# A two-layer gated cross-attention and expert kernel: sync-queue order at the start, one root moved ahead of a split, four PSUM banks at the end

**Profile.** One profiled execution on the slowest core, in us unless ns is written; L12 is line 12 of the kernel. 1 busy time (PEld: TensorE's weight loads), 2 busy tenths in 40 slices (PEclk: granted clock), 3 DMA queues, 4 the chain that ended last, 5 costly groups with the idle time before them and its releaser, 6 DMA issues.

```text
span 925.1 us, 17722 instructions
## 1 busy us (share of the span) xinstructions
PE 875.1 (95%) x5854; PEld 798.2 (86%) x5854; DVE 537.8 (58%) x1143; ACT 429.7 (46%) x938; POOL 276.5 (30%) x319
## 2 busy tenths in 40 slices
PE   8899899999969999997899999999999999999996
PEld 6677678999957778785888899999999999999985
DVE  5467665555568786658344464655647363636556
ACT  3445555777746555543134362534536261625340
POOL 6233332777765334124554002010010202020100
PEclk9899999999979999999899999999999999999998
DMA  8143124477620000011311342322322231423152
GB/s 302 24 142 120 61 100 153 151 225 226 192 72 6 7 5 5 6 48 34 107 61 41 103 126 72 108 72 91 89 67 74 85 113 50 132 65 108 42 182 91
DMA packets 74838, 86.94 MB, mean 94 GB/s; under 512 B 31188, under 2 KB 46962, under 8 KB 74668
## 3 DMA queue, kind: packets, MB, share of 16 engines
q1 hardware_dynamic: 70956, 79.86, 28.3%
q0 software_dynamic: 3552, 6.55, 2.1%
q10 hardware_dynamic: 288, 0.01, 0.0%
HBM read 64.08 MB, written 23.63 MB: 95 GB/s over the span
## 4 chain that ended last, share of the span: by engine, by line
PE 83%; DVE 5%; SPq 4%; ACT 2%; issue 2%; DMA 2%; POOL 1%; ACTq 0%; DVEq 0%; POOLq 0%
PE score L267 13%; PE score L269 13%; PE score L268 13%; PE bank_p L267 7%; PE bank_p L268 7%; PE bank_p L269 7%; PE bank L581 5%; PE score L561 4%; PE bank_p L572 3%; SPq L328 3%; PE bank L601 3%; PE bank L593 2%; PE bank L522 2%; PE bank L860 1%; DVE residual L1693 1%
## 5 line engine op out<-in xcount | busy, mean ns | idle before, releaser
L1101 ACT ACTIVATE silu<-score 128x366 f32<-128x366 f32 (+1 forms) x144 | 72.6, 504 | 286.2 <-PE score L269 286.2
L1448 DVE TENSOR_TENSOR prod<-silu,score 128x366 f32<-128x366 f32 (+1 forms) x144 | 82.0, 569 | 116.2 <-ACT silu L1101 112.5
L267 PE MATMUL score<-xe_hi,w_hi 128*128 128x366 f32 x448 | 149.1, 333 | 0.0
L269 PE MATMUL score<-xe_hi,w_lo 128*128 128x366 f32 x448 | 148.1, 331 | 0.0
L268 PE MATMUL score<-xe_lo,w_hi 128*128 128x366 f32 x448 | 148.1, 331 | 0.0
L267 PE MATMUL bank_p<-w_hi,hid_hi 128*122 128x256 f32 (+1 forms) x464 | 133.7, 288 | 9.8 <-DVE residual L1530 6.3
L1926 POOL DMA_INDIRECT slots_out<-yh,home_of x42 | 40.8, 972 | 336.6 <-DVE yh L1574 336.6
L268 PE MATMUL bank_p<-w_lo,hid_hi 128*122 128x256 f32 (+1 forms) x464 | 132.0, 285 | 0.0
L269 PE MATMUL bank_p<-w_hi,hid_lo 128*122 128x256 f32 (+1 forms) x464 | 131.8, 284 | 0.0
L267 PEld LDWEIGHTS bank_p<-w_hi,hid_hi 128*122 128x122 f32 (+1 forms) x464 | 87.7, 189 | 11.3 <-DVE residual L1530 6.5
L1765 POOL TENSOR_TENSOR w_lo<-raw,w_hi 128x512 fp32r<-128x512 f32 x62 | 82.3, 1359 | 26.6 <-ACT w_hi L927 24.9
(11 more groups left out here) (195 smaller groups left out, 1756.4 us busy)
## 6 DMA issues: line engine op xcount, KB each, us to landing
raw<-w_second_d SPq DMA_DIRECT2D x108, 256.0 KB, 2.6
raw<-w_first_d SPq DMA_DIRECT2D x72, 256.0 KB, 3.5
slot_rows<-yh SPq DMA_DIRECT2D x8, 771.0 KB, 3.4
yh<-slot_rows SPq DMA_DIRECT2D x8, 674.6 KB
v_blk<-values SPq DMA_DIRECT2D x256, 5.0 KB, 2.0
slots_out<-yh SPq DMA_DIRECT2D x8, 512.0 KB, 4.6
wa<-attn_w_d SPq DMA_DIRECT2D x8, 256.0 KB, 4.6
yh<-slots_out SPq DMA_DIRECT2D x4, 512.0 KB, 7.8
```

The costliest lines, as they stand in the source:

```text
L267: nc.tensor.matmul(o, a_hi, b_hi, start=start, stop=False)
L269: return nc.tensor.matmul(o, a_lo, b_hi, start=False, stop=stop)
L1101: nc.scalar.activation(silu[0:rows_n, buf, 0:width], src, ACT.Silu).then_inc(silu_done, 1)
L1448: nc.vector.tensor_tensor(prod[0:rows_n, buf, 0:width], silu[0:rows_n, buf, 0:width], up, ALU.mult).then_inc(gu_free, 1)
```

**Timings so far.**

| what | value |
|---|---|
| median of 3 runs | 925.39 us (923.41 to 926.14) |
| the profiled execution's own time | 927.21 us |
| its span | 925.1 us |
| granted TensorE clock, mean | 0.982 of full speed |
| PE busy | 875.1 us (95%), 5854 matmuls |
| PE weight loads busy | 798.2 us (86%) |
| DVE busy | 537.8 us (58%) |
| ACT busy | 429.7 us (46%) |
| POOL busy | 276.5 us (30%) |
| chain that ended last | PE 83%, DVE 5%, SP's queue 4%, ACT 2%, issue 2%, DMA 2%, POOL 1% |

**Computes.**

```python
x = x + tanh(g_xattn[0]) * L0_xattn(layernorm(x), ctx)        # 8 batches x 256 rows, 77 keys, 16 heads of 16
x = x + tanh(g_ffn[0])   * L0_ffn(layernorm(x))               # 8 experts, each takes 32 rows of every batch, D_FF 704
x = x + tanh(g_xattn[1]) * L1_xattn(layernorm(x), ctx, ctx)
x = x + tanh(g_ffn[1])   * L1_ffn(layernorm(x))               # layernorm(g, b), top 2 of 7 experts, capacity 732, one shared expert

def L1_ffn(x):                                                # h = layernorm(x) * g + b
    out = shared(h) + sum over 2 choices of gate * expert(h)  # silu(h W1) * (h W3) @ W2, D_FF 1024
```

**Change tried.** Opening, SP: the nine weight pieces are no longer loaded ahead of `attention_loads(0)`; pieces 0 to 2, 3 to 5 and 6 to 8 are issued at the end of steps 0, 1 and 2. The key weights of layer 1 move from before the first value store to step 2, the value weights stay in step 1. The zero store to the padded keys is issued first, and its wait comes behind the first value store. The store of value group 1 moves between the two placings of step 0, that of group 2 stays between those of step 1. The zero pairs move: batch 0's into step 2, one pair in each of steps 3 to 7, and the last two pairs behind the loop. ACT waits for pieces 0 to 2 before step 2 and for 3 to 5 behind it.

Attention: POOL's `rstd2_of` comes ahead of the weight piece's subtraction (line 1791); DVE's first pass of the second norm in layer 1 becomes `centre2` and comes ahead of `max_sub(g, 3)`.

End: the four last down products go to four banks (`bank_p[0]`, `bank_p[1]`, `bank[0]`, `bank[1]`) and no longer wait for `ys_done`; the four `low2` of the last down weights move from DVE to POOL; DVE's `add_routed` begins two steps earlier.

```diff
@@ SP @@
             def values_step(layer, b, n):
                 g = b + B * layer
-                if layer == 0 and n == 2:
-                    sp.wait_ge(v_out, values_stored(0, 3))
+                early = layer == 0 and n is not None
+                if early:
+                    sp.wait_ge(v_out, values_stored(0, n + 1))
                 place_values(g, 0)
-                if layer == 0 and n == 1:
-                    store_values(0, 2)
-                    matrix(1, V).then_inc(wv_in, 16)
+                if early and n < 2:
+                    store_values(0, n + 1)
                 place_values(g, 1)
-                if layer == 0 and n == 0:
-                    store_values(0, 1)
-                    sp.wait_ge(v_out, values_stored(0, 2))
-                else:
-                    if layer == 0 and n == 1:
-                        first_pieces(layer, 0)
-                    first_pieces(layer, b)
+                if early:
+                    for m in range(3 * n, 3 * n + 3):
+                        sp.dma_start(raw[:, m, :], w_first[0, m]).then_inc(raw_in[m], 16)
+                    if n == 1:
+                        matrix(1, V).then_inc(wv_in, 16)
+                    if n == 2:
+                        sp.wait_ge(k_psum, 1)
+                        matrix(1, K).then_inc(wk_in, 16)
+                if layer == 0 and (n is None or n == 2):
+                    zero_slots(b - 2)
             def attention_loads(layer):
                 if layer == 0:
                     sp.wait_ge(zeros, 1)
-                    sp.wait_ge(k_psum, 1)
-                    matrix(1, K).then_inc(wk_in, 16)
                     sp.dma_start(v_d[:, KV:, :], yh_rows[...]).then_inc(v_pad, 16)
+                    store_values(0, 0)
                     sp.wait_ge(v_pad, 16)
-                    store_values(0, 0)
-                    sp.wait_ge(v_out, values_stored(0, 1))
...
+                if layer == 0:
+                    zero_slots(B - 2)
+                    zero_slots(B - 1)
...
-            for m in range(M0 + 3):
-                sp.dma_start(raw[:, m, :], w_first[0, m]).then_inc(raw_in[m], 16)
             attention_loads(0)
@@ PE @@
+            def last_down(j):
+                if j == 0:
+                    pe.wait_ge(yr_copied, YR_FREE + TT * E1)
+                    pe.wait_ge(xe_ready, 4 * (E1 + 1))
+                down(last_banks[j][:, 0:D], j * P, P, shared_base(EARLY) if j == 0 else None).then_inc(ys_psum, 1)
@@ DVE, attention_step @@
                 max_sub(g, 2, start)
                 if final_step:
                     normalise_out(g - 1, 1)
+                if layer == 1 and two:
+                    centre2(b - 2, g - 2)
                 max_sub(g, 3, start)
@@ DVE, end @@
             for f in range(FT):
                 shared_hidden(EARLY, f)
-                if 0 < f < 5:
-                    low2(3 * E0 + 4 * (STREAM - 1) + f - 1, f - 1, FT + f - 1)
-                if f >= 4:
-                    ...
-                    add_routed(f - 4)
+                if f >= 2:
+                    add_routed(f - 2)
-            for j, tiles in enumerate((tuple(range(4, 13)), (13,), (14,), (15,))):
-                ...
+            for t in range(FT - 2, 14):
+                add_routed(t)
+            for j in range(4):
                 dve.wait_ge(final, 13 + j)
                 shared_add(EARLY, j)
+                if j < 2:
+                    add_routed(14 + j)
@@ POOL, attention_step @@
+                if two:
+                    rstd2_of(layer, g - 2)
                 ...                                  # the weight piece's subtraction, line 1791
-                if two:
-                    rstd2_of(layer, g - 2)
@@ POOL, end @@
+            for j in range(4):
+                low2(3 * E0 + 4 * (STREAM - 1) + j, j, FT + j)
```

More of the change, by code:

```diff
@@ L198, in flamingo_program @@
                  bank_p[0][:], bank_p[1][:]]
+        last_banks = (bank_p[0], bank_p[1], bank[0], bank[1])
         x_first, x_second, x_rest, small_in, rows_in, zero_out = (
@@ L830, in shared_down @@
             def shared_down(c, j):
-                if isinstance(c, int) and c == EARLY and j == 0:
-                    pe.wait_ge(yr_copied, YR_FREE + TT * E1)
                 if not isinstance(c, int) or 4 * c + j >= 2:
@@ L847, in shared @@
                     shared_gate_up(c, f)
-                shared_down_weights(0 if not isinstance(c, int) or c < EARLY else STREAM - 1)
+                if isinstance(c, int) and c == EARLY:
+                    shared_down_weights(STREAM - 1)
+                    for j in range(4):
+                        last_down(j)
+                    return
+                shared_down_weights(0)
                 for j in range(4):
@@ L1062, in attention @@
                 if layer == 0:
-                    for m in range(M0):
+                    for m in range(3):
                         act.wait_ge(raw_in[m], 16)
                 attention_step(layer, 2, 2)
+                if layer == 0:
+                    for m in range(3, M0):
+                        act.wait_ge(raw_in[m], 16)
                 with act.Fori(3, B - 1) as b:
@@ L1267, in norm, with centre2 @@
                 normalise(lambda h: xs_row(b, h), xn, mv, rstd, rstd_done, xn_ready, g)
-            def norm2(layer, b, g, first):
-                if not first:
-                    dve.wait_ge(xn2t_psum, g)
-                if layer == 0:
-                    normalise(lambda h: xs_row(b, h), xn2, mv2, rstd2, rstd2_done, xn2_ready, g)
-                    return
+            def centre2(b, g):
+                dve.wait_ge(xn2t_psum, g)
                 if not (isinstance(b, int) and b == 0):
@@ L1282, in norm2 @@
                 last.then_inc(h_step, 1)
+            def norm2(layer, b, g, first):
+                if layer == 0:
+                    if not first:
+                        dve.wait_ge(xn2t_psum, g)
+                    normalise(lambda h: xs_row(b, h), xn2, mv2, rstd2, rstd2_done, xn2_ready, g)
+                    return
                 dve.wait_ge(rstd2_done, g + 1)
@@ L1425, in attention @@
                     norm2_stats(B - 2, g - 1, False)
+                if layer == 1:
+                    centre2(B - 2, g - 1)
                 norm2(layer, B - 2, g - 1, False)
@@ L1432, in attention @@
                     keep_logits(B - 2, bank[0])
+                    centre2(B - 1, g)
                 norm2(layer, B - 1, g, False)
@@ L1529, in shared_add @@
                 two = xs[:, 4 * c + j, :]
-                nc.vector.scalar_tensor_tensor(out=two, in0=bank_p[j % 2][:, 0:D], scalar=tanh_gate[:, 3:4], in1=two,
+                src = last_banks[j] if c == EARLY else bank_p[j % 2]
+                nc.vector.scalar_tensor_tensor(out=two, in0=src[:, 0:D], scalar=tanh_gate[:, 3:4], in1=two,
                                                op0=ALU.mult, op1=ALU.add).then_inc(ys_done, 1)
@@ L1689, in add_routed @@
             def add_routed(t):
+                if t % 4 == 0:
+                    dve.wait_ge(gathered[t // 4], 16 * 2)
                 for k in range(2):
```

11 lines of the change are left out of this document (removed).

**Effect.** The kernel now needs 2.3% less time.

The changed kernel takes 904.03 us (median of 4 runs, 903.52 to 905.3), the one before it 925.76 us beside it (923.41 to 926.8): a ratio of 0.9769, 95% interval 0.9757 to 0.9781. The profiled execution took 904.48 us, its span is 902.4 us and its mean clock 0.994. The forecast was 904.0 for the median and 905.8 for the profiled execution.

A forecast was written before the change was run, and what follows sets the result against it. PE, busy 95% of the span, was taken as the bound; gains of 5.6 + 8.4 + 1.7 + 5.7 = 21.4 us took the profiled execution from 927.2 to 905.8, the median to 904.0; range 900.5 to 910.5.

The forecast's parts named there:

- Opening, first wait: First attention's start: PE's 3.88 us wait for the first values and 3.07 us of half clock go, 6.95 gained.
- New wait at batch 1: Opening: PE waits a new 1.8 us for batch 1's values, possibly 0.5, or 3 with one stall more.
- What is late next: Opening, sync queue's later placings: new wait at batch 1, 0.2 of 0.69 left at batch 2, PE slower from step 3.
- Root ahead of the split: First attention: all five PE waits on `xn2`, 1.7 us each, go with 0.6 us of margin; gain 8.4 us.
- Rival 2: First attention: another input comes due behind the root and takes half of the 8.4 us; 908; chance 0.10.
- Second attention: First pass ahead: three looped PE waits shrink by 0.2 us, first and last go; gain 1.7, bounds 0 and 2.7.
- End: Last downs: PE's 6.26 us wait goes, DVE becomes the bound, last store costs 0.3; gain 5.7 us.
- Splits on POOL at nothing: Last chunk: a colliding DVE operation takes 0.43 us more, covered by 0.68 freed per step; priced at nothing.
- Rival 3: Last chunk: POOL's splits hold up DVE in three steps, 1.8 us late at the end; 905.8; chance 0.10.
- Rival 1: Opening: SP too late for batch 1, wait grows from 1.8 towards 3.9 us with half clock; 909; chance 0.12.
- Rival 4: Before the first expert layer: zero pairs land slowly beside weight pieces; 927 if 40 us; chance 0.02.
- Rival 5: Opening: first values still wait, padded-key store lands late, 6.9 us stay; 911; chance 0.06.

The follow-up runs named there:

- run 3: Kernel before with only the reordered sync queue and split ScalarE waits of the opening: 919.37 us, ratio 0.9933.
- run 6: Changed kernel with the first attention's zero pairs moved between the two halves of a value placing: 904.89 us.
- run 1: Kernel before with only GpSimd's root of the second norm ahead of its weight split: 920.78 us, ratio 0.9941.
- run 4: Changed kernel with GpSimd's weight split in the first attention waiting until behind VectorE's normalising operations: 903.74 us.
- run 2: Kernel before with only the last chunk's edits (four banks, splits on GpSimd, adds two steps earlier): 920.1 us, ratio 0.9933.
- run 5: Kernel before with only the second norm's first pass ahead in the second attention: 922.23 us, ratio 0.9960.
- Run 8: Changed kernel with the last four downs in two banks again, third and fourth waiting for shared_add: 910.55 us.
- run 7: Changed kernel with zero pairs between the placing halves and the weight split behind the normalising operations: 904.4 us.
- run 10: Changed kernel, zero pairs between placing halves, split behind normalising operations, sync queue's loop written out with constant addresses: 902.09 us.

**Why the prediction was right, and where not.**

*Opening, first wait: right.* The values wait for no DMA and the half clock is gone; run 3 alone gives 6.4 us by its median and 5.0 by the landmark in its trace, where 5.6 was forecast.

*New wait at batch 1: right in kind.* 0.48 us in the changed kernel, 1.75 and 1.78 in runs 3 and 6. *What is late next* stopped one batch too early: step 3 was counted as safe ("72.8" against "73.2"), and the wait of 0.46 at 73.85 is that margin of 0.4 missed by 0.9. The last batch was not counted at all. There PE's step is shorter (without its wait it wants the values 12 us after the last ones, where a step takes 15), and the placing behind a zero pair was 1.03 us late.

*Root ahead of the split: the step that failed.* "The whole wait goes, with 0.6 us of margin": the root is in time, but the moved split landed on the normalising operations behind it. I asked what the split's own readers would lose and not what it would hold up. 2.0 of the 8.4 us stayed; run 1 shows it alone and run 4 removes it. The prediction did name a remainder of this size, 2 us "if only DVE's margin failed", but without a cause, and left it out of the sum. Rival 2 (another input comes due and takes half of the 8.4) did not come.
The rule of the Trainium skill, page "SBUF — State Buffer", section "Who interferes with whom", which I had weighed only for the end, names `tensor_scalar` among the VectorE operations that can take both ports and then contend with GpSimd, one of them blocked for the other's whole instruction. Here the trace agrees: 1480 ns against 402, beside a split of 1.28 us.

*The parts were summed as if they stood alone.* In the traces they do not quite. By the first attention's last residual add, the root gives 2.9 us and the opening 5.0, together 7.8 (run 3's trace holds a spell of half clock that the changed kernel's has not), and both in one kernel 11.8 (159.18 to 147.42). The root's gain at batch 2 needs the values of batch 2 at 57, which the old queue order does not deliver; there the root alone runs into a 3.05 us wait and a spell of half clock. The medians do not show it: the gains of runs 1, 2, 3 and 5 are 5.0, 5.7, 6.4 and 3.5, together 20.6, against 21.7 for the whole change, and each of the four is uncertain by about 2. How large the interaction is stays open. By the landmarks the change fell 2.3 us short of the forecast up to the first expert layer, and that the sum met the measurement anyway rests on the next two points.

*Second attention: mis-sized.* 2.7 us, the upper bound, not 1.7. I let the looped steps give 0.2 each, DVE's idle time; they gave all of PE's wait; with the pass ahead of the last subtraction only the root and the bias stand between it and the result.

*Clock at the changes of stage: no term.* 2.4 us came from shorter spells of half clock in this execution, and either length comes with either kernel's code. This is luck. It stands against the 2.3 that the first attention fell short by.

*End: right.* 5.8 for 5.7, DVE back to back. Run 8 shows that it is not to be had without the banks. *Splits on POOL at nothing: right for the total*, though an add beside one lasts 1.52 us and not 0.43 more than its 0.48: it ends only after the split that began before it (875.03 against 874.75). That fits the rule of that page of the Trainium skill, one side blocked for the other's whole instruction. DVE's idle time covers it. Rival 3's mechanism is real and its price is nil here.

*Rivals 1, 4 and 5* did not come: no clock fell before 150 us, no wait on `zero_out` stood in front of the first expert layer, and the padded keys were in time.

*The range.* Its low end is added up wrongly: 904.0 less 1.3 and 1.2 is 901.5, not 901.3, so the range should have begun at 900.7.

**What to carry to other kernels.**

When an operation is moved out of the way of a waiting engine, list what runs beside its new place, on shared ports too, and price that as a wait. When two limits lie within a microsecond of each other (here VectorE's normalised rows and the sync queue's placings), curing one may show nothing until the other is cured: read which wait grew, not the time alone. A queue that issues some sixteen small transfers a step is an engine with a rate of its own; count its microseconds a step beside the bound's, keep its addresses constant where it runs near that bound, and put each wait where its data is used.

**What the runs showed of the hardware that I had not expected.**

- A placing from the sync queue costs 0.81 us with register addresses (13.03 for 16) and 0.64 with constant ones (10.17 for 16), for the same 5 KB transfers (runs 7 and 10).
- `tensor_scalar` on VectorE with a single SBUF tensor is held up by a GpSimd split for up to 1.08 us (1480 against 402 ns). An add of two SBUF tensors is held for 1.04 (1.52 against 0.48). In both the split had begun first.
- The same wait of PE, 1.8 us long, was followed by about 3 us at the 1.2 GHz level in some executions (run 3 at 75, run 2 at 81 us) and not in others. The spell in front of the second attention ended at 263 us in the changed kernel and at 266 in run 4, which was 1.2 us earlier there. So a single trace of this kernel carries 1 to 2 us of chance in a stage that holds such a spell, while the second attention, which holds none, agrees within 0.1 us over all traces with the same code there.
